# Feed forward of a macaron block: the shifted half normalised by ScalarE, other sets for the next norm, fewer table loads

### Which function is being tuned?

```python
def shift_token(t):                    # second half of the channels comes from the token before
    t1, t2 = jnp.split(t, 2, axis=-1)
    t2 = jnp.pad(t2, ((0, 0), (1, 0), (0, 0)))[:, :-1]
    return jnp.concatenate([t1, t2], axis=-1)

def _layer(x, wqkv, qs, ksc, wo, lg, lb, w1, b1, w2, b2):
    ...                                # windowed attention, x = x + o @ wo
    h = shift_token(x)
    mu = h.mean(-1, keepdims=True)
    var = h.var(-1, keepdims=True)
    h = (h - mu) / jnp.sqrt(var + 1e-05) * lg + lb
    h = h @ w1 + b1
    a, g = jnp.split(h, 2, axis=-1)
    h = a * jax.nn.gelu(g, approximate=False)
    x = x + h @ w2 + b2
    return x
...
x = x + 0.5 * _L0_ffn_ref(_layernorm(x), ...)
x = x + _L0_attn_ref(_layernorm(x), ...)      # begins with a second norm, rms_norm
x = x + 0.5 * _L0_ffn_ref(_layernorm(x), ...)
x = x + 0.5 * _L1_ffn_ref(_layernorm(x), ...)
...
```

### What does the change do?

Three things are changed, in the four feed forwards and in the heads of the attention blocks. First, the half of H that comes from the token before is normalised by ACT as `rstd * h + (-mean * rstd)`; DVE works out the shift `-mean * rstd` once for each set of 8 tiles and keeps the other half, and PE's transposes wait for both. Second, the last sets of the next norm hold 4, 2 and 2 tiles where they held 6 and 2. Third, the table load at the end of `feed_forward` moves ahead of ACT's last norms, and the loads at the heads of the two attention blocks are gone. The semaphores of the moments are merged into one that counts to five for each set.

```diff
@@ windowed_attention and sliding_attention, head of the ACT stream
-                    act.preload_act_table_set("natural_log_exp_and_others")
-
@@ feed_forward
-            groups = ((0, 8), (8, 8), (16, 8), (24, 6), (30, 2)) if ends else ()
+            groups = ((0, 8), (8, 8), (16, 8), (24, 4), (28, 2), (30, 2)) if ends else ()
...
                     def turned(i):
                         pe.wait_ge(F["norm"], base + i + 1)
+                        pe.wait_ge(F["norm_a"], base + i + 1)
...
+                    def normed(i):
+                        act.wait_ge(F["shift"], gbase + i // 4 + 1)
+                        for t in (2 * i, 2 * i + 1):
+                            last = nc.scalar.activation(H[:, t, 64:128], H[:, t, 64:128], ACT.Identity, bias=tmpb[:, t:t + 1],
+                                                        scale=rstd[:, t:t + 1])
+                        last.then_inc(F["norm_a"], 1)
+
+                    normed(0)
+                    normed(1)
                     for i in steps:
                         if inside(i):
                             copied(i)
                         if inside(i - 1):
                             gelus(i - 1)
-                        for k in range(len(groups) - 2):
+                        if inside(i + 2):
+                            normed(i + 2)
+                        for k in range(3 if ends else 0):
                             if i == 4 * k + 8:
                                 next_norm(k)
-                    for k in range(max(len(groups) - 2, 0), len(groups)):
+                    act.preload_act_table_set("natural_log_exp_and_others")
+                    for k in range(3, len(groups)):
                         next_norm(k)
-                    act.preload_act_table_set("natural_log_exp_and_others")
...
                     def norm(i):
                         dve.wait_ge(F["rstd"], gbase + i // 4 + 1)
+                        if i % 4 == 0:
+                            ts = slice(2 * i, 2 * i + 8)
+                            nc.vector.scalar_tensor_tensor(tmpb[:, ts], mean[:, ts], -1.0, rstd[:, ts], ALU.mult, ALU.mult
+                                                           ).then_inc(F["shift"], 1)
                         for t in (2 * i, 2 * i + 1):
-                            nc.vector.tensor_scalar(H[:, t, 0:64], Z[:, t, 0:64], mean[:, t:t + 1], rstd[:, t:t + 1],
-                                                    ALU.subtract, ALU.mult)
-                            last = nc.vector.tensor_scalar(H[:, t, 64:128], H[:, t, 64:128], mean[:, t:t + 1], rstd[:, t:t + 1],
+                            last = nc.vector.tensor_scalar(H[:, t, 0:64], Z[:, t, 0:64], mean[:, t:t + 1], rstd[:, t:t + 1],
                                                            ALU.subtract, ALU.mult)
                         last.then_inc(F["norm"], 1)
...
-                            if k < len(groups) - 2 and i == 4 * k + 7:
+                            if k < 3 and i == 4 * k + 7:
                                 next_norm(k)
-                    for k in range(max(len(groups) - 2, 0), len(groups)):
+                    for k in range(3, len(groups)):
                         next_norm(k)
```

More of the change, by code:

```diff
@@ L1130, in bass_macaron @@
         dev = fb("dev", [P, NT, 4])
-        F = {k: sem("f_" + k) for k in ("half_z", "dev", "square", "sum", "stats", "spread", "halves", "var", "eps", "rstd", "norm", "t", "yT", "up", "gelu", "u", "down",
+        F = {k: sem("f_" + k) for k in ("shift", "norm_a", "moment", "half_z", "stats", "var", "eps", "rstd", "norm", "t", "yT", "up", "gelu", "u", "down",
                                         "half", "res")}
@@ L1304, in moments @@
                         nc.vector.tensor_reduce(mean[:, ts], parts4[:, :, :, 1], AX.X, ALU.add)
-                        nc.vector.tensor_reduce(var[:, ts], parts4[:, :, :, 2], AX.X, ALU.add).then_inc(F["spread"], 1)
-                        dve.wait_ge(F["spread"], gbase + g + 1)
-                        nc.vector.tensor_scalar(mean[:, ts], mean[:, ts], 0.25, None, ALU.mult).then_inc(F["halves"], 1)
+                        nc.vector.tensor_reduce(var[:, ts], parts4[:, :, :, 2], AX.X, ALU.add).then_inc(F["moment"], 1)
+                        dve.wait_ge(F["moment"], 5 * (gbase + g) + 1)
+                        nc.vector.tensor_scalar(mean[:, ts], mean[:, ts], 0.25, None, ALU.mult).then_inc(F["moment"], 1)
                         nc.vector.tensor_scalar(var[:, ts], var[:, ts], 1.0 / C, None, ALU.mult)
-                        dve.wait_ge(F["halves"], gbase + g + 1)
+                        dve.wait_ge(F["moment"], 5 * (gbase + g) + 2)
                         nc.vector.tensor_tensor(dev[:, ts], parts4[:, :, :, 1], mean[:, ts].unsqueeze(2).to_broadcast([P, 8, 4]),
[L1311 to L1316, removed]
+                                                ALU.subtract).then_inc(F["moment"], 1)
+                        dve.wait_ge(F["moment"], 5 * (gbase + g) + 3)
+                        nc.vector.tensor_tensor(dev[:, ts], dev[:, ts], dev[:, ts], ALU.mult).then_inc(F["moment"], 1)
+                        dve.wait_ge(F["moment"], 5 * (gbase + g) + 4)
+                        nc.vector.tensor_reduce(tmpb[:, ts], dev[:, ts], AX.X, ALU.add).then_inc(F["moment"], 1)
+                        dve.wait_ge(F["moment"], 5 * (gbase + g) + 5)
                         nc.vector.scalar_tensor_tensor(var[:, ts], tmpb[:, ts], 0.25, var[:, ts], ALU.mult, ALU.add).then_inc(F["var"], 1)
```

### What did one profiled run look like?

How to read it: one execution, slowest core, us unless ns; L and a number is a source line. 1 busy time by engine, 2 the same in 40 slices (tenths; PEclk the granted TensorE clock), 3 DMA queues, 4 the chain that set the end, 5 groups by cost and what they waited for, 6 DMA issues and landing times. The chain is left out here.

```text
span 2715.3 us, 76948 instructions
## 1 busy us (share of the span) xinstructions
PE 2252.1 (83%) x28564; PEld 1626.8 (60%) x28564; DVE 1937.3 (71%) x4911; ACT 1453.7 (54%) x4074; POOL 1289.4 (47%) x1351
## 2 busy tenths in 40 slices
PE   2999888999779999999899978999793481997084
PEld 1777685777666777776577766777682251554042
DVE  5777676777665676676777766777686872897982
ACT  2788636888446665665688834888542011333011
POOL 1777515777453333333677713777550172112056
PEclk9999999999889999999899989999996595999577
DMA  2111111111112222221111110111104022001012
GB/s 82 34 39 37 31 40 26 39 38 37 59 39 64 58 57 58 57 57 49 29 38 37 37 51 12 37 38 39 28 1 122 10 42 43 2 2 42 22 29 34
DMA packets 119038, 108.40 MB, mean 40 GB/s; under 512 B 39568, under 2 KB 96912, under 8 KB 117904
## 3 DMA queue, kind: packets, MB, share of 16 engines
q1 hardware_dynamic: 107408, 95.10, 13.7%
q0 software_dynamic: 11264, 8.40, 2.2%
HBM read 27.01 MB, written 12.58 MB: 15 GB/s over the span
## 5 line engine op out<-in xcount | busy, mean ns | idle before, releaser
L728 POOL TENSOR_TENSOR t<-qn,comb 128x512 f32<-128x512 f32 x256 | 321.9, 1280 | 133.9 <-DVE qn L635 133.9
L714 POOL TENSOR_TENSOR t<-t 128x256 f32<-128x256 f32 x256 | 180.8, 728 | 264.7 <-DVE t L584 264.7
L1099 POOL TENSOR_TENSOR qk<-t 128x512 f32<-128x512 f32 x128 | 161.4, 1284 | 300.4 <-issue 277.9
L512 ACT ACTIVATE prob<-psS,negmax 128x128 f32<-128x128 f32 x1024 | 279.3, 392 | 3.5 <-DVE negmax L629 3.4
L593 DVE COPY kRs<-psS 128x512 f32<-128x512 f32 x128 | 88.5, 691 | 214.1 <-PE psS L346 214.1
L1011 DVE TENSOR_TENSOR t<-psF,VA 128x1024 f32<-128x1024 f32 x128 | 155.7, 1218 | 83.2 <-PE psF L841 79.0
L519 ACT COPY probT<-psPO 128x512 f32<-128x512 f32 x256 | 149.0, 583 | 67.0 <-PE psPO L375 65.8
L714 POOL TENSOR_TENSOR qk<-t 128x256 f32<-128x256 f32 x256 | 183.0, 739 | 0.3
L601 DVE TENSOR_REDUCE ss<-sq 128x8 f32<-128x512 f32 x256 | 172.7, 675 | 11.0 <-ACT sq L472 11.0
L584 DVE TENSOR_TENSOR t<-psF,comb 128x512 f32<-128x512 f32 x256 | 173.6, 678 | 6.4 <-ACT sq L472 5.0
L629 DVE TENSOR_REDUCE negmax<-psS 128x4 f32<-128x512 f32 x256 | 164.5, 683 | 8.6 <-PE psS L365 7.0
(11 more groups left out here) (349 smaller groups left out, 6396.4 us busy)
## 6 DMA issues: line engine op xcount, KB each, us to landing
VA<-V SPq DMA_DIRECT2D x256, 130.0 KB, 2.4
VW<-V SPq DMA_DIRECT2D x256, 65.0 KB, 2.2
VW<-V SPq DMA_DIRECT2D x256, 32.5 KB, 1.9
comb<-in_rope_a SPq DMA_DIRECT2D x4, 1024.0 KB, 6.7
yd<-Z SPq DMA_DIRECT2D x8, 512.0 KB, 3.3
H<-Z SPq DMA_DIRECT2D x128, 31.8 KB
WA<-in_wqkv SPq DMA_DIRECT2D x3, 768.0 KB, 4.3
E<-in_ew SPq DMA_DIRECT2D x2, 1024.0 KB, 7.3
```

The source lines that it names most:

```text
L512: last = nc.scalar.activation(prob[:, q, s, :], psS[:, q, s * P:(s + 1) * P], ACT.Exp, bias=negmax[:, q, s:s + 1])
L714: return nc.gpsimd.tensor_tensor(out[:, a, :, 32 * h:32 * h + 32], x[:, a, :, 32 * h:32 * h + 32], y[:, a, :, 32 - 32 * h:64 - 32 * h], AL ...
L728: last = nc.gpsimd.tensor_tensor(out[:, 1], qn[:, 1], comb[:, u % TPB, x, 1].unsqueeze(1) .to_broadcast([P, HG, HD]), ALU.mult)
L1099: last = nc.gpsimd.tensor_tensor(qk2[:, u % 2, :, :, 32 * h:32 * h + 32], t1[:, :, :, 32 * h:32 * h + 32], t2[:, :, :, 32 - 32 * h:64 - 32 ...
```

### How fast was the old version?

| | |
|---|---|
| time, median of 3 runs | 2716.71 us (2715.61 to 2716.83) |
| the profiled execution | 2717.1 us, span 2715.3 us, mean granted clock 0.922 |
| PE busy | 2252.1 us (83%) |
| DVE busy | 1937.3 us (71%) |
| ACT busy | 1453.7 us (54%) |
| POOL busy | 1289.4 us (47%) |
| ACT table loads at line 465, 940, 1271, 1289 | 4, 1, 4, 4 of 1283 ns each |
| H half-tile normalisations on DVE, line 1322 and 1324 | 128 and 128, 43.8 and 42.3 us busy in sum |

### Did it help?

The kernel needs nearly the same time, 0.36% less.

The changed kernel takes 2706.31 us (median of 6 runs, 2704.80 to 2711.12) beside 2716.77 us for the kernel before on the same chips: 10.5 us less, ratio 0.9964, 95% interval 0.9951 to 0.9977. Timed once more on another chip, unaltered, it took 2705.72 us, ratio 0.9962 (0.9949 to 0.9976).

A forecast was written before the change was run, and what follows sets the result against it. PE was taken to set the step in the first and third feed forward, DVE to be late in the others. Gains of 0.5 + 2.2 + 2.6 + 1.5 + 4.5 = 11.3 us, less some, gave 2707.0 us, range 2702.0 to 2713.0.

The forecast's parts named there:

- the 1.6 us that it took off for later waits: Whole kernel: some of the summed 11.3 us was taken off for gains that later waits swallow; the prediction named no amount.
- The feed forwards in which PE sets the step: First and third feed forward: taking two half tiles off DVE gives nearly nothing, perhaps 0.5 us in all at the starts.
- The feed forwards with the next norm: DVE is late there: 1.5 us gained in the second, 0.7 in the fourth, where ACT's norms take back a part.
- The ends: Second feed forward: 1.3 us from smaller last sets and 1.28 from the moved load, together 2.6 us; fourth: 1.5 us.
- The heads: Attention block heads: without the load, ACT's first copy gains about 0.9 of each 1.28 us, five times: 4.5 us.
- The forecast's rival: Copies behind norms awaiting DVE's shift cost 0.5 us in each of 64 steps, ending near 2740 us; slower overall got 0.05.
- The milder rival: Table loads come back inside the attention blocks, ending near 2712 us; no chance of its own was given.

### Why was the prediction right in its sum, and which terms missed?

It forecast 2707.0 us (2702 to 2713) and the kernel took 2706.3 us. The main cause of the 10.5 us is that three stretches in which one engine alone held all others back became shorter: two ends of feed forwards (4.0 us), the steps in which DVE was late (2.0 us), and the heads of five attention blocks, where a table load stood ahead of the first copy (3.7 us by the start of the first matmul, 2.5 to 3.1 us by the time with these loads put back alone). That is 9 to 10 us; the last 1 us or so is not resolved. That the forecast came within 0.7 us is in part luck: its terms add up to 11.3 us, two of them were too large, and the 1.6 us that it took off for later waits came from no row.

**The feed forwards in which PE sets the step: 0.5 us were forecast, nothing came.** Their steps took 69.4 and 69.6 us before and 69.3 to 69.6 us in two profiles of the changed kernel. Taking two half tiles off DVE buys nothing where PE works without a gap, 4.15 us a step. The 0.5 us for a quicker start was the wrong part: ahead of the first transpose DVE now makes a shift first, and the transpose of the first feed forward starts 1.14 us behind the end of POOL's power where it started 1.06 us behind it.

**The feed forwards with the next norm: 1.5 + 0.7 us forecast, 0.8 + 1.2 us measured.** DVE's backlog was the limit, and halving its normalisation shortened the steps. With DVE doing both halves again and all else changed, they were 1.0 and 1.5 us longer. The sum was right and its parts were not: in the second one DVE stands for POOL's power in any case, and as it gets there sooner it stands longer (the longest such stand grew from 3.1 to 3.7 us); in the fourth no such stand is longer than 0.8 us, and ACT's norms of eight tiles did not take back what the forecast had charged for them.

**The ends: 2.6 + 1.5 us forecast, 2.74 + 1.26 us measured.** The forecast was that smaller last sets let POOL's chain end sooner in the second one, and that a table load ahead of ACT's last norms costs nothing. From the last residual to the next block it took 9.85 and 5.34 us before and 7.11 and 4.08 us after. With 6 and 2 tiles as the last sets the second end grew by 1.30 us and the fourth not at all: with two powers in each chain POOL is what the end waits for, with one it is not. With the load behind the last norms both grew by 1.28 us, the whole load. The feed forwards without a next norm have no norms for the load to stand behind, so its place is the same in all kernels and their ends stayed at 1.12 to 1.14 us.

**The heads: 0.9 us for each of five loads forecast.** With the five loads put back alone the kernel took 2708.8 us, 2.5 to 3.1 us more. With three loads at each head it took 2721.7 us, 16.0 us more for 15 loads. The mechanism stands, that the load delays the first copy and the delay stays, but the term was too large. The copy came 0.77 to 0.92 us sooner, as forecast; the first matmul, which in four of the five blocks waits for a copy by DVE too, came only 0.65 to 0.81 us sooner (0.77 to 0.92 us behind the first transpose, where it came 1.57 us behind), 3.7 us in all five heads. The three loads delayed it by 16.6 us in sum and cost 16.0, so nearly all of such a delay stays, and one load at each head is worth some 3.6 us (an estimate: 3.7 x 16.0 / 16.6) where 4.5 were forecast.

On the load itself: the Trainium skill, ScalarE: Activation LUTs, section What ACT_TABLE_LOAD costs, puts a switch to another set at 1283 ns of load and about 1380 ns of drain. The loads here take 1283 ns, as it says; the drain does not show. Of the three loads in a row at a head the second and third switch the set; the three start 1.29 us apart, and the copy follows 1.29 us after the start of the last. The measurement decides, and the forecast's sum was made with 1.28 us.

**What could have made it slower did not.** The forecast's rival was that ACT's order, in which a copy stands behind a norm that waits for DVE's shift, would put 0.5 us into each of 64 steps. ACT does wait, 1.7 us in a typical one of every four steps, but the copy has 3.8 us between the end of PE's transpose and the next one and still ended 1.3 us ahead of that, and PE's step stayed 4.15 us. The milder rival, loads coming back inside the attention blocks, did not occur: the profile has no table load there, 15 in all where there were 20.

**What stays open.** The parts, undone one by one, cost 3.0, 6.7, 4.5 and 4.5 us (the heads' loads, the split, the sets, the load at the end) against the changed kernel's median of 2705.85 us over its 11 runs, 18.6 us in all, and the whole change gave 10.5. Only 2.5, 1.3 and 2.6 us of the last three lie in the stages which those parts touch; with the 3.7 us at the heads that makes 10.1 us, so by the stages the parts add up to the whole. In the profiles of the last three the five attention blocks took 1697.5, 1697.6 and 1696.8 us with 98, 101 and 94 us at the low clock, where the changed kernel has 1695.4 and 1691.6 us with 85 and 82. So the surplus fits more time at the low clock in blocks whose instructions are the same; that is a match and no proof, as one block (301.0 us with 16.4 and with 23.6 us at the low clock) did not follow it. Why the changed kernel meets less of it, whether by the moments at which its blocks start or by chance of these runs, is not settled, and no run here tells.

### What carries over to other kernels?

A seam between two stages is cut well by asking which engine ends last there and what it does meanwhile: a table load goes into the stretch where its engine waits anyway, and the last set of a serial chain is made small while the larger one is started earlier. Moving work off a busy engine pays only in the stages where that engine is late: here 2.0 us in two feed forwards and nothing in the two that look the same but for the next norm. A gain of a microsecond is read from the length of its own stage (here the ends repeated to 0.01 us and the steps to 0.3 us), as the time of each changed kernel moved by 4 to 7 us from run to run. A doubtful one is read from three times the dose, with an eye on whether the single dose is partly hidden, as the load at a head was.

### What did the runs show of the hardware?

- The granted clock fell at other places in two executions of the same kernel: in the second windowed block, whose first 5 us had full clock both times, its first low stretch lasted from 11.5 to 14.9 us in one and from 7.7 to 18.0 us in the other. The length of one attention block of the same instructions moved by up to 3.3 us (303.8 and 300.5 us, with 23.6 and 14.0 us of it at the low clock).
- The kernel before repeated closely (2715.1 to 2719.7 us over all its runs), and the changed one, in 11 runs, spread over 2703.5 to 2711.1 us.
- Table loads that switch the set follow one another at 1.29 us, with no gap to the copy behind them.
- A half tile of 128x64 with scale and bias from tiles took ACT 0.44 us, two in a row 0.77 us, where a whole tile of 128x128 took 0.49 us and eight in a row 3.18 us: halving the width saves ACT little.
